# Two-layer transformer on eight cores: the second layer written anew as one block for attention and one for the slot network

**Trace summary.** The page is one execution under the profiler, slowest core; times in us unless marked ns, Lnnn a source line. Parts: engine busy times, 40 slices in busy tenths (PEclk is TensorE's granted clock), DMA queues, the critical chain, the costliest instruction groups (busy, mean ns, idle before and its releaser), DMA issues. The chain is left out here.

```text
span 5606.4 us, 60148 instructions; the slowest of 8 cores (5539.7 to 5606.4 us)
## 1 busy us (share of the span) xinstructions
PE 3162.8 (56%) x19294; PEld 1731.0 (31%) x19628; DVE 1396.2 (25%) x3567; ACT 1420.3 (25%) x1956; POOL 816.0 (15%) x1052
## 2 busy tenths in 40 slices
PE   7834478833444499999999147344433346121416
PEld 4311133222222266666666113111111113010412
DVE  5523356451000000000000544111111113425211
ACT  1723367611000022222221112333322220110111
POOL 3412133003000001333322200000000000200100
PEclk9867789966767799999988568555555556565556
DMA  4799990277999999999997420000000002400623
GB/s 107 83 109 109 110 108 10 83 160 197 205 209 208 221 330 326 323 329 323 326 321 248 161 49 1 1 1 0 0 1 0 1 0 76 100 2 4 85 37 120
DMA packets 241829, 712.77 MB, mean 127 GB/s; under 512 B 22702, under 2 KB 109230, under 8 KB 194424
## 3 DMA queue, kind: packets, MB, share of 16 engines
q0 software_dynamic: 174848, 484.74, 41.1%
q1 hardware_dynamic: 66680, 224.16, 11.9%
HBM read 734.95 MB, written 203.95 MB: 167 GB/s over the span
## 5 line engine op out<-in xcount | busy, mean ns | idle before, releaser
L1908 PE MATMUL m_pa<-m_xst,m_ring 128*128 128x256 bf16 x5888 | 756.1, 293 | 347.5 <-DMA m_ring<-L_ffn_w_fc 318.8
L1908 PEld LDWEIGHTS m_pa<-m_xst,m_ring 128*128 128x128 bf16 x5888 | 613.2, 105 | 507.6 <-issue 377.7
L1921 PE MATMUL m_py<-m_ring,m_mix 128*128 128x512 bf16 x2762 | 672.8, 388 | 10.6
L1948 ACT ACTIVATE m_mix<-m_pa,m_b1s 128x256 bf16<-128x256 f32 x736 | 308.4, 470 | 1436.3 <-PE m_pa L1908 1436.3
L1316 ACT ACTIVATE AXA<-a_psc,a_sma 128x1024 bf16<-128x1024 f32 x512 | 546.5, 1126 | 380.3 <-PE a_psc L1225 364.2
L522 ACT ACTIVATE AXA<-ps_sc_l,SM 128x2048 bf16<-128x2048 f32 (+3 forms) x256 | 339.6, 1327 | 789.7 <-PE ps_sc_l L490 781.3
L501 PE MATMUL ps_ctx_l<-AC,AXA 128*128 128x65 bf16 x2176 | 159.9, 240 | 507.7 <-DVE AXA L536 507.7
L1921 PEld LDWEIGHTS m_py<-m_ring,m_mix 128*128 128x128 bf16 x2944 | 292.2, 100 | 323.0 <-issue 62.7
L501 PEld LDWEIGHTS ps_ctx_l<-AC,AXA 128*128 128x128 bf16 x2176 | 126.1, 126 | 702.0 <-issue 702.0
L1238 PE MATMUL a_pcx<-AXA,a_vx 128*128 128x512 bf16 x963 | 310.3, 400 | 12.8 <-issue 9.1
L490 PE MATMUL ps_sc_l<-AB,AXA 128*128 128x512 bf16 x586 | 295.6, 623 | 10.2 <-issue 10.1
(11 more groups left out here) (408 smaller groups left out, 3358.3 us busy)
## 6 DMA issues: line engine op xcount, KB each, us to landing
w1s<-L_ffn_w_fc POOLq DMA_DIRECT2D x32, 1024.0 KB, 65.5
w2s<-L_ffn_w_proj POOLq DMA_DIRECT2D x32, 1024.0 KB, 75.1
m_ring<-L_ffn_w_fc POOLq DMA_DIRECT2D x32, 1024.0 KB, 75.1
m_ring<-L_ffn_w_proj POOLq DMA_DIRECT2D x32, 1024.0 KB, 84.8
w1s<-m_ring SPq DMA_DIRECT2D x32, 1024.0 KB, 12.0
w2s<-m_ring SPq DMA_DIRECT2D x32, 1024.0 KB, 12.3
m_ring<-w1s SPq DMA_DIRECT2D x32, 1024.0 KB, 23.4
m_ring<-w2s SPq DMA_DIRECT2D x32, 1024.0 KB, 21.4
```

Of the source, the lines that this page charges most:

```text
L1908: ins = te.matmul(ps_a[:, g, jj * 256:(jj + 1) * 256], w1r(c)[:, f0:f0 + 128], xst(s, dc), start=(dc == 0), stop=(dc == 7))
L1921: ins = te.matmul(ps_y[:, u, n * 512:(n + 1) * 512], hb(c)[:, j * 256 + u * 128:j * 256 + (u + 1) * 128], w2r(c)[:, j * 1024 + n * 512:j * ...
L1948: ins = s.activation(hb(c)[:, j * 256:(j + 1) * 256], ps_a[:, g, jj * 256:(jj + 1) * 256], AF.Gelu_apprx_tanh, bias=SB1S[:, 32 * (sl % 2) ...
```

**Timings so far.**

| | before |
|---|---|
| median of 3 runs | 5587.88 us (5580.93 to 5674.36) |
| profiled execution | 5607.95 us, span 5606.4 us |
| TensorE matmul busy | 3162.8 us, 56% of the span |
| TensorE weight load busy | 1731.0 us, 31% |
| VectorE busy | 1396.2 us, 25% |
| ScalarE busy | 1420.3 us, 25% |
| GpSimd busy | 816.0 us, 15% |

**Task.**

```python
def layer1(x):
    # attention: 16 query heads, 4 key and value heads, causal
    h = layernorm(x)
    q = (h @ Wq.T).reshape(b, s, 16, 64)        # Wq, Wk, Wv, Wo are used transposed
    k = (h @ Wk.T).reshape(b, s, 4, 64)         # each repeated for 4 query heads
    v = (h @ Wv.T).reshape(b, s, 4, 64)
    probs = softmax(q @ k.T / 8 + causal)
    x = x + (probs @ v) @ Wo.T
    # slots: each token goes to the best 8 of 64 slots
    h = layernorm(x)
    logits = (gelu([h, mean(S)] @ w1 + b1) @ w2 + b2) / (abs(tau) + 0.1)
    alpha = softmax over the top 8 of logits, 0 elsewhere            # 2048 x 64
    si = (alpha.T @ h) / (alpha.sum(0) + 1e-8)                       # 64 x 1024
    gi = si @ Wih.T + bih;  gh = S @ Whh.T + bhh                     # 64 x 3072
    S_new = gru(gi, gh, S)
    y = layernorm(S_new + softmax(q(S_new) @ k(S_new).T) @ v(S_new)) * g + b
    return x + (alpha @ (y @ wvp + bvp)) @ wo + bo
```

**Change tried.**

- Layer 1 is two blocks. In the first, the gather of the expert outputs, the sum, the layer norm, the projections, the attention and its output product run together. The work is cut into four groups of 512 queries. After group 0 is projected, 320 steps follow, 32, 64, 96 and 128 of them for the four groups; one step is one pair of heads and one key tile, with two score products, one exponential of 128 x 1024 (less on the diagonal) and two value products of up to 512 columns. The projections of the next group, and in the last group the output products of the three before it, are dealt over the steps in units of one matmul.
- The scores of step U+2 are issued ahead of the value products of step U-1. In layer 0 (not changed) they are issued ahead of those of step U. Six exponential tiles are held.
- Softmax is divided once per group, not per head.
- The second block does the whole slot network, with weights in a ring of 14 tiles and no transposes of them.
- The transposes of the layer 1 weights move: 44 tiles of 128 x 1024 go to the last steps of layer 0's attention and 24 into the routing block; they are stored in device memory as bfloat16.
- The zeroing of the experts' input (46 stores) moves from the routing block to the start of layer 0's attention. The weights Wo of layer 0 are cast by the DMA and no longer by GpSimd. x is parked in device memory in the routing block.
- The store of the output runs behind each tile of the last product, and no longer in a block of its own.

The core of the diff, in the order of the list of engines; about 1,400 removed lines of the old layer are not shown:

```diff
+                for i in range(2 * NSLOT):
+                    sy.dma_start(out=st["xs"][i * 128:(i + 1) * 128, :], in_=st["ZRB"][:]).then_inc(K.sem("M_zrd"), 16)
...
+                for n in range(NWA):
+                    sy.wait_ge(S["wte"], n + 1)
+                    sy.dma_start(out=st["wt_s"][n * 128:(n + 1) * 128, :], in_=wev(n)).then_inc(S["wts%d" % (n % 4)], 16)
...
+                def wtrans(n):
+                    te.wait_ge(S["wtl%d" % (n % 4)], 16 * (n // 4 + 1))
+                    if n == 0:
+                        te.wait_ge(S["tc"], NG)
+                        te.wait_ge(S["ng"], NP)
+                    if n >= 2:
+                        te.wait_ge(S["wte"], n - 1)
+                    for c in range(8):
+                        ins = te.transpose(ps_wt(n)[:, c * 128:(c + 1) * 128], wst(n)[:, c * 128:(c + 1) * 128], IDN[:])
+                    ins.then_inc(S["wtp"], 1)
...
+                    for n in range(NWA):
+                        if wt_step(n) == U:
+                            wtrans(n)
...
+                for t in range(TT):
+                    sy.dma_start(out=st["x_park"][t * 128:(t + 1) * 128, :],
+                                 in_=AX[:, t * 1024:(t + 1) * 1024]).then_inc(S["xpk"], 16)
...
+                def whtrans(n):
+                    te.wait_ge(S["whl%d" % (n % 2)], 16 * (n // 2 + 1))
+                    if n >= 2:
+                        te.wait_ge(S["whe"], n - 1)
+                    for c in range(8):
+                        ins = te.transpose(ps_wh[:, n % 2, c * 128:(c + 1) * 128], whst(n)[:, c * 128:(c + 1) * 128], IDN[:])
+                    ins.then_inc(S["wht"], 1)
...
+                for n in range(2, NWH):
+                    gp.wait_ge(S["wht"], n - 1)
+                    gp.dma_start(out=whst(n), in_=wt_source(inp, WT_HH + n)).then_inc(S["whl%d" % (n % 2)], 16)
...
+def l1_job(k):
+    if k < J_WOUT:
+        return "prep", k // JPREP, k % JPREP
+    return "out", (k - J_WOUT) // JOUT, (k - J_WOUT) % JOUT
+
+
+def l1_units(k):
+    kind, g, j = l1_job(k)
+    if kind == "prep":
+        return 10 if j == 18 else (1 if j == 19 else 8)
+    return 1 if j < 8 else 8
+
+
+def l1_span(p):
+    if p < 3:
+        return range(JPREP * (p + 1), JPREP * (p + 2))
+    return range(J_WOUT, J_WOUT + 3 * JOUT) if p == 3 else range(J_WOUT + 3 * JOUT, J_WOUT + 4 * JOUT)
+
+
+def l1_table(p):
+    steps = 32 * (p + 1)
+    units = [(k, m) for k in l1_span(p) for m in range(l1_units(k))]
+    tail = units[-1:] if p < 3 else []
+    body = units[:len(units) - len(tail)]
+    n, room = len(body), steps - 4
+    table = [body[s * n // room:(s + 1) * n // room] if s < room else [] for s in range(steps)]
+    table[steps - 2] = table[steps - 2] + tail
+    return table
+
...
+                def gather(t):
+                    if t == 0:
+                        gp.wait_ge(K.sem("M_yst"), 32 * NSLOT)
                     if t >= 3:
-                        gp.wait_ge(S["cmb"], 2 * (t - 2))
...
+                        gp.wait_ge(S["c2"], t - 2)
...
+                                              in_offset=IOA(ap=KPU[:, 2 * t + k:2 * t + k + 1], axis=0)
                                               ).then_inc(S["g%d" % (t % 3)], 16)
...
+                def scores(U):
+                    p, s, i, kt = phase_of(U)
+                    o = off_of(p, kt)
+                    if s == 0:
+                        te.wait_ge(S["fe"], JPREP * (p + 1) - 2)
+                    if U >= 2:
+                        te.wait_ge(S["ex"], U - 1)
+                    for h in range(2):
+                        a, z = 64 * h, 64 * h + 64
+                        ins = te.matmul(ps_sc[:, U % 2, h * 512 + o:(h + 1) * 512],
+                                        KT[a:z, (i // 2) * 2048 + kt * 128:(i // 2) * 2048 + (kt + 1) * 128],
+                                        QT[a:z, i * 2048 + p * 512 + o:i * 2048 + (p + 1) * 512], start=True, stop=True)
+                    ins.then_inc(S["sc"], 1)
+
+                def values(U):
+                    p, s, i, kt = phase_of(U)
+                    o = off_of(p, kt)
+                    te.wait_ge(S["ex"], U + 1)
+                    if kt >= 4 * p:
+                        te.wait_ge(S["mk"], 32 * p + 4 * i + kt - 4 * p + 1)
+                    n = 8 * p + i
+                    for h in range(2):
+                        if kt == 0 and n >= 1:
+                            te.wait_ge(S["cn"], 2 * n - 1 + h)
+                        ins = te.matmul(ps_cx[:, h, o:512], vstat(h, i // 2, kt), pt(U)[:, h * 512 + o:(h + 1) * 512],
+                                        start=(kt == 0), stop=(kt == 4 * p + 3))
+                    ins.then_inc(S["av"], 1)
+
...
+                te.wait_ge(S["ini"], 1)
+                for k in l1_span(-1):
+                    for m in range(l1_units(k)):
+                        unit(k, m)
+                te.wait_ge(S["cst"], 32)
+                scores(0)
+                scores(1)
+                for U in range(320):
+                    p, s, i, kt = phase_of(U)
+                    if U + 2 < 320:
+                        scores(U + 2)
+                    if U >= 1:
+                        values(U - 1)
+                    for k, m in tables[p][s]:
+                        unit(k, m)
+                values(319)
+                for k in l1_span(4):
+                    for m in range(l1_units(k)):
+                        unit(k, m)
...
+                    s.wait_ge(S["sc"], U + 1)
+                    if U >= 6:
+                        s.wait_ge(S["av"], U - 5)
+                    s.activation(pt(U).rearrange("p (h n) -> p h n", h=2)[:, :, o:512],
+                                 ps_sc[:, U % 2, :].rearrange("p (h n) -> p h n", h=2)[:, :, o:512],
+                                 AF.Exp, bias=neg(p)[:, i:i + 1], scale=0.125).then_inc(S["ex"], 1)
...
+                def ln_a(t):
+                    v.wait_ge(S["g%d" % (t % 3)], 32 * (t // 3 + 1))
+                    v.wait_ge(S["xi%d" % (t % 3)], 16 * (t // 3 + 1))
+                    self_(v.scalar_tensor_tensor(xin(t), gy(t, 0), C1(t), xin(t), op0=ALU.mult, op1=ALU.add))
+                    v.scalar_tensor_tensor(xin(t), gy(t, 1), C2(t), xin(t), op0=ALU.mult, op1=ALU.add).then_inc(S["c2"], 1)
+                    v.wait_ge(S["c2"], t + 1)
+                    stats(xin(t), t, mv(t), "stt")
+
+                def ln_b(t):
+                    v.wait_ge(S["rs"], t + 1)
+                    if t >= 8:
+                        v.wait_ge(S["fp"], JPREP * (t // 4 - 2) + t % 4 + 1)
+                    v.tensor_scalar(lnb(t), xin(t), mv(t)[:, 0:1], mv(t)[:, 3:4],
+                                    op0=ALU.subtract, op1=ALU.mult).then_inc(S["ln"], 1)
...
+                def context(U):
+                    p, s, i, kt = phase_of(U)
+                    v.wait_ge(S["av"], U + 1)
+                    cols = slice(p * 512, (p + 1) * 512)
+                    for h in range(2):
+                        a, z = 64 * h, 64 * h + 64
+                        e = 64 - 64 * h
+                        v.tensor_copy(QT[a:z, i * 2048:(i + 1) * 2048][:, cols], ps_cx[a:z, h, :])
+                        if i == 0:
+                            if p >= 1 and h == 0:
+                                v.wait_ge(S["rc"], p)
+                            v.tensor_scalar(SUMS[e:e + 8, :], ps_cx[e:e + 8, h, :], IDF[e:e + 8, e:e + 1], None,
+                                            op0=ALU.mult).then_inc(S["cn"], 1)
+                        else:
+                            v.wait_ge(S["cn"], 2 * (8 * p + i) - 1 + h)
+                            v.scalar_tensor_tensor(SUMS[e:e + 8, :], ps_cx[e:e + 8, h, :], IDF[e:e + 8, e + i:e + i + 1],
+                                                   SUMS[e:e + 8, :], op0=ALU.mult, op1=ALU.add).then_inc(S["cn"], 1)
...
+                for n in range(4):
+                    for hc in range(4):
+                        hidden(4 * n + hc)
+                        if n < 3:
+                            trans(4 * n + 4 + hc)
+                        if n >= 1:
+                            logits(4 * (n - 1) + hc)
+                    for k in range(6 * n, 6 * n + 6):
+                        ghs(k)
...
+                te.wait_ge(S["ste"], 1)
+                te.wait_ge(S["ghe"], 3)
+                for n in range(24):
+                    wring(24 + n)
+                    bk = (6, 7, 4)[n // 8]
+                    for c in range(8):
+                        ins = te.matmul(PS[:, bk, (n % 8) * 64:(n % 8 + 1) * 64], wr(24 + n)[:, c * 128:(c + 1) * 128],
+                                        SIT[:, c * 64:(c + 1) * 64], start=(c == 0), stop=(c == 7))
+                    ins.then_inc(S["gip"], 1)
...
+                for t in range(TT):
+                    if t >= 2:
+                        te.wait_ge(S["oe"], t - 1)
+                    for n in range(2):
```

(125 more changed lines are left out.)

2230 lines of the change are left out of this document (779 added, 1451 removed), and 18 rows, old and new, of tables (E, S).

**Predicted.** The prediction took the second layer to be bound by its chain, not by an engine. It summed 3100 us before that layer, 75 for layer 0, 590 attention, 290 slot network and 20 barriers and clearing to about 4080 us, range 3930 to 4250.

**After the run.** Change in run time: -24.8%.

The new kernel takes 4177 to 4204 us where the kernel before takes 5561 to 5588 us; the ratio, taken over runs on the same chip, is 0.7517 (95% interval 0.7491 to 0.7542). The profiled execution took 4176.6 us with a span of 4175.0 us.

A forecast was written before the change was run, and what follows sets the result against it.

The forecast's parts named there:

- a chain with no engine at its bound, replaced by a pipeline: Second layer: its chain is the bound, no engine is; a pipeline that layer 0 already runs replaces it.
- The price of an attention step: Second layer's attention: 1.35 us a step, taken from 119 layer 0 steps in 160 us; 320 steps together about 455 us.
- the forecast's mean of 1.42 us a step: Second layer's attention: 60 to 90 us for 32 steps, 90 for 64, 125 for 96, 165 for 128, about 455.
- the first 32 steps would be slow: Second layer's attention: the first 32 steps carry five projection matmuls each and take 60 to 90 us.
- 75 us for it: Layer 0: zeroing, 68 transposed weight tiles and parked x, in its attention and routing, cost 75 us together.
- joins a stretch where DMA is already full: Layer 0's attention: zeroing falls where DMA share is 1.02 and 89 steps take 280 us; part of the 75 us.
- The slot network: Second layer's end: a serial chain of small operations stays, but its weights arrive ahead; about 290 us.
- 19 for the start: Start of second layer: gather, norm and projection of group 0, not overlapped, add about 100 us.
- 5 for the output product: End of second layer's attention: the last group's output product adds 35 us.
- 20 for barriers: Second layer: barriers and clearing add 20 us.

**Why the prediction was right, and which of its steps were off.**

**The outcome.** The forecast was 4080 us within 3930 to 4250; the kernel takes about 4190. The main cause of the gain is that work of the second layer that ran one engine after another now overlaps or is no longer there. That much the forecast had: a chain with no engine at its bound, replaced by a pipeline. Of the 1431 us between the two profiled spans, the attention's steps gave 526 (1130 to 604), the slot network 659 (849 to 190), the start of the layer 286 (405 to 119) and the output product 81; layer 0 took 121 back. For the steps this is shown by a run: the new kernel with no scores issued ahead, and the value products in their own step, took 4739 us, 577 more, and its steps 1183 us. The new shapes and the projections between the steps were still there in that run, and with them alone the steps are no shorter than those of the old attention; that the scores of step U+2 are in TensorE's queue while ScalarE works on U+1 is what shortens them. With the delay of the value products, 45 us by itself, it is worth 577 of the 1374 us between the two kernels on that chip. For the slot network it is read from the two traces and was not isolated: its four engines were busy for 675 us in 849 before and for 207 in 190 after, so most of it is work that was removed or moved, such as the transposes of the recurrent weights, and less of it is overlap.

**The barriers were not it.** A reader of the code would blame the barriers of the old layer, 39 of them, where the new one has 4. With 35 empty ones put back the kernel took 4175 to 4194 us, and the gap in its trace was 35.6 us longer: 1.0 us each. What cost, as the two traces are read here, was that between two barriers mostly one engine worked at a time.

**The price of an attention step was the term most undersized.** The prediction took 1.35 us from layer 0, where a step has two score products, one exponential and two value products as well, and came to 455 us for 320 steps. They took 604. Its own number holds where nothing interferes: 277 of the steps took 1.38 us on average. It left out two holds that layer 0 does not have in the stretch from which the price came.

One is the hand-over from one pair of heads to the next. Layer 0 has two banks for its products and alternates; here each head has one, and TensorE waits until VectorE has copied the products and added the sums, four operations of 0.68 to 0.75 us. The 19 hand-overs with nothing else in them took 3.5 us each. Without the sums, which are two of the four operations, the kernel took 4078 to 4094 us, 74 us less, and the steps were 58 us shorter. Copies and the mask in the same queue are the part that stays. A kernel with two banks for each head was not run.

The other is larger and stands in ScalarE's queue: the one-column operations of the layer norms and of the norms of queries and keys, put in at fixed steps. In 23 steps such an operation waited over 1 us for VectorE, 119 us in all, and the next exponential stood behind it, once for 5.2 us after its scores were there. These 23 steps took 152 us, 6.6 us each, and 12 of them hold a hand-over too. At the forecast's mean of 1.42 us a step they are 120 us too long, the 19 plain hand-overs 40 us, and the rest 10 us too short. In the stretch of layer 0 from which the price came, ScalarE ran 119 exponentials and nothing else. This hold is read from the trace; no run took it out.

**The clock follows the waits.** TensorE's granted clock over the steps was 0.81, in turns of full (2.4 GHz) and half (1.2 GHz). In the hand-over at 3854 to 3857 us it waited 0.94 and 0.98 us for VectorE, and a pair of score products took 0.39 us before it and 0.61 us behind it. In the third group of queries the clock fell at six of the eight hand-overs; without the sums it stayed full there for 78 us on end, and the mean of that group went from 0.86 to 0.94. Over all steps the mean was 0.85 without the sums, 0.52 with no scores ahead, and 0.50 in the old attention, where TensorE was busy 449 of 1130 us. The Trainium skill, TensorE: Matmul & The Clock Gate, HAM oscillation — how this bites in real kernels, says that a loop whose matmuls alternate with waits for a DMA transfer loses the full clock again and again. The four means (0.85, 0.81, 0.52 and 0.50, with TensorE busy for 78, 76, 55 and 40% of the steps) fit that, though the waits here are for VectorE and ScalarE, and those in the hand-over were of about 1 us. The clock is the likely reason why taking the lookahead away cost more than was expected, 3.7 us a step for 2.7 to 3.2: a 512-column product took 0.63 us for 0.38.

**Two heads side by side.** In the timeline of the new kernel a pair of score products, 64 rows each, takes 0.39 us at full clock, and one of them takes 0.387 us in the median, so the second costs next to nothing. The Trainium skill, TensorE: Matmul & The Clock Gate, Part 3: Packing small matmuls — row/col tiling, says that products in different tiles of the array run concurrently; the trace agrees.

**The delay of the value products** was not priced in the prediction. Issued in their own step, they cost 45 us (4199 to 4211 us), and TensorE's wait for the mask grew from 23 to 71 us. That wait is on diagonal steps alone.

**Dealing the projections over the steps** was in the forecast as the reason that the first 32 steps would be slow. With all of them in one piece near the end of each group the kernel took 4178 to 4189 us, 27 us more, at the edge of what can be told from nothing. What they hide, they give back in longer steps.

**Layer 0.** The forecast had 75 us for it, in good part for zeroing that "joins a stretch where DMA is already full". That step was wrong: at step 448 of layer 0's attention the new kernel was 3 us ahead. The 12 MB had gone through almost whole in the first 140 us, ahead of that stretch, where the DMA share had been 0.43 and became 0.67. The costs were elsewhere: 46 us in the last 64 steps, where 44 weight tiles are loaded and transposed (TensorE waited 22 us for the loads; no run took them out), and 98 us in routing. Without the 24 tiles of Whh there the kernel took 4070 and 4099 us, 95 and 66 less, and routing 187 us as before: GpSimd loads them through two buffers, each load waiting for the transposes of the tile before the last (156 us in all), and the scatter of the tokens stands behind all of them. About 24 us came back in the experts' stage, which took 1733 for 1757 us; why was not tried.

**The slot network** was forecast at 290 us and took 190. All four of its parts were shorter: hidden layer and logits 71 for 100, slot input and gates 47 for 75, slot attention and norm 32 for 50, outputs 40 for 65. The errors thus partly cancelled: 149 us too little for the steps, 46 for layer 0, 19 for the start and 5 for the output product, against 100 too much for the slot network and 20 for barriers, which the stages above contain. That is 99 us, from the sum of 4075 to the span of 4175. So luck had a part in it: with the slot network and the barriers sized rightly, the same sum would have come out 120 us lower, 220 us below the measured span.

**What to carry to other kernels.**

When a stage's engines add up to no more than its length, look for what makes them take turns, and put the producer's next work in the queue two steps ahead before anything else; the barriers themselves were 1 us each. Price a pipelined step from a neighbour only after checking that it has as many buffers at every hand-over, and that nothing else stands in the queues of its engines: here every tenth step was a hand-over, at 3.5 us for 1.38, and a 0.2 us operation put into ScalarE's queue before its input was ready stood there for 5 us on average, 23 times. Work that is moved out of a stage has a price where it lands, and it is highest in a queue that something else stands behind.

**What the runs showed of the hardware.**

An empty barrier of all five engines takes 1.0 us. Taking away waits seems to pay twice: leaving out 64 VectorE operations of 0.74 us, 47 us in all, shortened the steps by 58 us, as the granted clock over them went from 0.81 to 0.85. And a chain of scores, exponential and value products runs almost wholly at half clock: 0.52 over 1187 us, though TensorE was busy for 657 of them.
